# Attention's causal masks: for the first attention's maxima by powers of two in the spare rows of q and k, for the second's scores on small tiles of TensorE

## Chip, core and metric

The kernel runs on one core of a Trainium2 chip. The metric is device time in microseconds (us) of one execution, the median of several. The engines that matter are TensorE (PE, matrix products; PEld is its weight load), VectorE (DVE), ScalarE (ACT), GpSimd (POOL) and the DMA queues, of which SP issues most.

## The reference

Two transformer blocks over 8 batches of 256 tokens of 128 channels. Cut to what matters:

```python
x = layernorm(x + attn1(x))            # 16 query heads of 8, ONE key head and ONE value head of 8
x = layernorm(x + ffn(x))
# attn1: rope on q and k, att = q k^T / sqrt(8); att above the diagonal = -inf; softmax; @ v; @ Wo + bo
# ffn:   h = x + attn2(rmsnorm(x, g1));  return h + moe(rmsnorm(h, g2))
# attn2: 16 query heads of 64, 4 key/value heads of 64, rotary, scores masked by tril, softmax, @ v, @ wo
# moe:   router, top 2 of 8 experts of width 256, capacity n/8, the slots mixed by the softmaxed scores
```

Both attentions are causal within a batch: a query sees the keys at its own place and before it.

## The kernel before

A batch is two tiles of 128 tokens. Causal scores of a batch are three blocks of 128 keys by 128 queries: DIAG0 (keys of tile 0, queries of tile 0), OFF (keys 0, queries 1; nothing is masked) and DIAG1 (keys 1, queries 1). Each block is computed for all 16 heads in two halves of eight heads, so a batch has six "chunks" of 128 x 1024 scores, two PSUM banks each; exponentials are taken by ACT, one chunk at a time (L1949 for the first attention, L1958 for the second, about 1 us each).

The softmax is stabilised by each query's maximum. It is found by a second computation of the scores, queries on partitions: twelve banks `am0` to `am11` a batch for the first attention, `bm0` to `bm11` for the second, each reduced by a DVE instruction (L1375, `rmax_a` and `rmax`). `am0` to `am3` hold four heads by the 128 keys of tile 0, `am4` to `am11` two heads by all 256 keys. Each bank is filled by two products: a mask (the identity times `qmask`, `mask_rows`, L720, 512 or 256 columns) and the real product on top of it (L854 for `am`, L982 or L986 for `bm`, 512 columns). The negated maxima return to the real scores as one more row: row 24 (`NROW`) of each 32-row strip of the first attention's q (k has a one there), so that q and k take 25 of 32 rows there, and a tensor `nrow` for the second.

In the second attention's scores (`scores(s, pair)`, two chunks in four banks at a time), each bank is opened by one product of 128 rows: `add_row` (identity, first row all ones) or `top_row` (first row alone) times `nrow`, whose row 0 holds the negated maxima and whose other rows hold the mask (L961). Three products by 64-row halves for each of the banks follow (L972, 12 for a pair). The first attention's scores open a diagonal block otherwise: sixteen products of 32 x 32 tiles of the mask, four row groups by four column groups (L757), then four products on 25 rows, one in each row group (L762).

Work is a pipeline over steps `s` = -4 to 7. A step takes batch `s + AHEAD[stage]` through each stage: PA projects, rotates and transposes for the first attention (`turn_keys_a`, L836, is the transposes of its keys), MA takes its maxima, SA its scores and values, TA its output projection and norm, PB projects for the second attention, MB its maxima, SB its scores, TB its output. Steps -3, -2, 6 and 7 have programs of their own (`second_step`, `third_step`, `routing_step`, `last_step`); steps -1 to 5 share one; the experts come behind step 7. PE's products other than scores go through four PSUM banks `ps_r` in rotation, in the order written by hand in `ORDER` and `OPENING`: a product waits until the engine that empties its bank (DVE, ACT or POOL) is done with the fill four places before. Scores have four banks of their own, `ps_st`. A wait counts completions: `probs_b` counts the second attention's exps done.

## Time and profile before

| | us |
|---|---|
| median of 3 runs | 528.93 (528.9 to 529.56) |
| profiled execution | 529.01 |
| its span | 527.2 |
| mean granted clock of TensorE | 0.964 |
| PE busy | 459.5 (87%) |
| DVE busy | 367.2 (70%) |
| ACT busy | 233.3 (44%) |
| POOL busy | 162.6 (31%) |

The span runs from the first to the last instruction on the core; the execution's time holds some 1.8 us more around it. An engine's busy share is a mean over stages that differ, and a granted clock of 1.00 stands for TensorE's level of 2.4 GHz, about half of it for that of 1.2 GHz.

### The profile page before, as it was taken

The page shows a single profiled execution, that of the slowest core. Times are in us where ns is not written, and L with a number is a line of the kernel's source. Part 1 is how long each engine was busy: PE and PEld are TensorE (multiplying, and loading weights), DVE is VectorE, ACT ScalarE, POOL GpSimd, SP SyncE. Part 2 cuts the span into 40 slices and gives each one's busy share as a digit, 9 for nine tenths or more (in the row PEclk, how much of TensorE's full clock was granted, in tenths as well). Part 3 has the DMA queues.
Part 4 walks back from the last instruction along what each step waited for, and adds up shares of the span by engine and source line. Part 5 has one row for each costly group of instructions (what it writes and reads, how often), then busy time and mean ns, then how long its engine had stood idle before and what let it go on. Part 6 is the DMA issues. An engine that isn't in the chain of part 4 may idle for free.

```text
span 527.2 us, 8296 instructions
## 1 busy us (share of the span) xinstructions
PE 459.5 (87%) x2932; PEld 253.9 (48%) x2932; DVE 367.2 (70%) x1006; ACT 233.3 (44%) x448; POOL 162.6 (31%) x204
## 2 busy tenths in 40 slices
PE   3766876999999999999999999989988989889940
PEld 1423434445355645645563646446344636566630
DVE  3535688866877686788669777848974545765785
ACT  1252632565384267427543842654243241444532
POOL 5411040410243132315202430403413555043452
PEclk9989898999999999999999999999999899899985
DMA  6500000000002003000300030030071163023223
GB/s 210 201 2 2 1 2 1 1 1 2 2 19 65 2 3 82 2 2 2 82 2 2 13 71 2 3 81 2 2 218 24 34 163 103 1 61 113 62 72 99
DMA packets 19094, 23.93 MB, mean 45 GB/s; under 512 B 2630, under 2 KB 15374, under 8 KB 18158
## 3 DMA queue, kind: packets, MB, share of 16 engines
q1 hardware_dynamic: 15308, 18.29, 12.8%
q0 software_dynamic: 1648, 4.07, 2.7%
q10 hardware_dynamic: 2098, 1.05, 0.7%
q8 instruction: 24, 0.39, 0.3%
q14 instruction: 16, 0.13, 0.1%
HBM read 16.81 MB, written 6.28 MB: 44 GB/s over the span
## 4 chain that ended last, share of the span: by engine, by line
PE 71%; DVE 17%; ACT 5%; issue 3%; POOL 2%; DMA 1%; ACTq 1%; POOLq 0%; DVEq 0%
PE ps_r L1007 8%; PE ps_r L1031 7%; PE ps_st L972 7%; PE ps_r L720 6%; PE ps_r L877 5%; PE ps_st L1277 5%; PE ps_st L961 4%; PE ps_r L778 4%; PE ps_r L854 4%; PE ps_r L1020 4%; DVE rmax_a L1375 2%; PE ps_r L986 2%; PE ps_r L1297 2%; DVE rmax L1375 2%; ACT pt L1958 2%
## 5 line engine op out<-in xcount | busy, mean ns | idle before, releaser
L611 POOL TENSOR_TENSOR qkr<-qkr,prod 128x512 f32<-128x512 f32 (+1 forms) x48 | 52.3, 1095 | 176.2 <-DVE prod L1497 176.0
L1375 DVE TENSOR_REDUCE rmax_a<-ps_r 128x2 f32<-128x512 f32 (+1 forms) x96 | 63.0, 687 | 49.8 <-PE ps_r L854 49.8
L1375 DVE TENSOR_REDUCE rmax<-ps_r 128x2 f32<-128x512 f32 (+1 forms) x96 | 62.4, 684 | 17.2 <-PE ps_r L986 12.8
L720 PE MATMUL ps_r<-cbt 128*128 128x256 bf16 (+1 forms) x192 | 63.9, 333 | 5.3 <-ACT qbuf L2004 2.8
L1958 ACT ACTIVATE pt<-ps_st 128x1024 f32<-128x1024 f32 x48 | 47.0, 1020 | 35.8 <-PE ps_st L972 35.8
L648 POOL TENSOR_TENSOR oT<-pvb,oT 128x1024 f32<-128x1024 f32 x14 | 32.9, 2372 | 69.9 <-DMA oT<-inv_dram 69.9
L1949 ACT ACTIVATE pt<-ps_st 128x1024 f32<-128x1024 f32 x48 | 46.5, 1023 | 16.1 <-PE ps_st L762 15.9
L2037 ACT ACTIVATE pvb<-ps_r 128x512 f32<-128x512 f32 x32 | 19.0, 597 | 74.4 <-PE ps_r L1007 74.1
L1007 PE MATMUL ps_r<-pt,vb 128*64 128x512 f32 x192 | 48.2, 608 | 2.2 <-ACT pt L1958 2.0
L1031 PE MATMUL ps_r<-wqkv,xT_b 128*128 128x512 f32 x96 | 49.2, 618 | 0.8 <-DVE prod L1497 0.5
L720 PEld LDWEIGHTS ps_r<-cbt 128*128 128x128 bf16 x192 | 19.0, 99 | 53.4 <-issue 38.8
L854 PE MATMUL ps_r<-kq_a 128*128 128x512 f32 x84 | 43.3, 553 | 0.0
L972 PE MATMUL ps_st<-qbuf,kbuf 64*128 64x512 f32 x288 | 39.7, 407 | 0.0
L972 PEld LDWEIGHTS ps_st<-qbuf,kbuf 64*128 64x128 f32 x288 | 25.2, 184 | 14.4 <-issue 10.2
L1494 DVE TENSOR_TENSOR qkr<-ps_r,cft 128x512 f32<-128x512 f32 (+1 forms) x48 | 28.6, 595 | 1.3 <-PE ps_r L1031 1.3
L877 PE MATMUL ps_r<-wob,oT 128*128 128x128 f32 x224 | 28.7, 287 | 0.0
L877 PEld LDWEIGHTS ps_r<-wob,oT 128*128 128x128 f32 x224 | 27.8, 202 | 1.3 <-issue 1.2
L986 PE MATMUL ps_r<-kbuf,qbuf 128*128 128x512 f32 x64 | 27.2, 486 | 0.0
L778 PE MATMUL ps_r<-pt,va 128*32 128x512 f32 x192 | 23.9, 600 | 2.8 <-DVE kbuf L1514 2.0
L961 PE MATMUL ps_st<-nrow,cbt 128*128 128x512 bf16 x96 | 25.5, 387 | 0.1
L1031 PEld LDWEIGHTS ps_r<-wqkv,xT_b 128*128 128x128 f32 x96 | 17.7, 197 | 15.4 <-issue 11.6
L1040 PE MATMUL ps_r<-cft,qkr 128*128 128x128 f32 x160 | 23.1, 279 | 2.2 <-DVE prod L1497 1.1
(245 smaller groups left out, 860.5 us busy)
## 6 DMA issues: line engine op xcount, KB each, us to landing
oT<-inv_dram SPq DMA_DIRECT2D x14, 512.0 KB, 5.8
xs_dram<-pvb SPq DMA_DIRECT2D x1, 2048.0 KB
pt<-in_L_ffn_w SPq DMA_DIRECT2D x2, 1024.0 KB, 7.8
ys_dram<-qkr SPq DMA_DIRECT2D x14, 128.0 KB, 1.8
qkr<-xs_dram POOLq DMA_DIRECT2D x4, 256.0 KB, 3.9
x_all<-in_L_attn_x ACTq DMA_DIRECT2D x1, 896.0 KB, 7.2
pvb<-xs_dram POOLq DMA_DIRECT2D x3, 256.0 KB, 4.3
out<-x_all SPq DMA_DIRECT2D x1, 640.0 KB, 3.8
```

The lines of the kernel that those rows point to most:

```text
L611: nc.gpsimd.tensor_tensor(part, part, prod[:, (3 * t + i) % 2, 0:w], ALU.add).then_inc(add_in, 1)
L720: nc.tensor.matmul(o[:, :, P * (i >= 4):], ident_b, qmask.unsqueeze(1).broadcast_to([P, heads, P]), start=True, stop=False, skip_group_che ...
L778: mm = nc.tensor.matmul(o[RG * a:RG * (a + 1), :], va[n % 2][:, kt, :], pt_a(kind)[:, 4 * a:4 * a + 4, :], start=i == 0, stop=i == len(blo ...
L854: nc.tensor.matmul(o, q, k, start=False, stop=True, skip_group_check=True).then_inc(full, 1)
L877: mm = nc.tensor.matmul(o[:, 0:C], of, wob[:, j, :], start=j == 0, stop=j == H // 2 - 1)
L961: nc.tensor.matmul(o[b], top_row if kind == OFF else add_row, nrow[:, G * hk:G * (hk + 1), P * qt:P * (qt + 1)], start=True, stop=False)
L972: mm = nc.tensor.matmul(o[b], k, q, start=False, stop=ql, tile_position=(DB * b, 0))
L1007: mm = nc.tensor.matmul(o[DB * b:DB * (b + 1), :], vb[s % 2][:, kt, hk, :], pt_b(kind)[:, G * hk:G * (hk + 1), :], start=j == 0, stop=j == ...
L1031: nc.tensor.matmul(o, xT_b[:, P * t:P * (t + 1)], wqkv[:, 512 * i:512 * (i + 1)], start=True, stop=True).then_inc(full, 1)
L1375: nc.vector.tensor_reduce(heads_of(i), ps_r[:, b, :].rearrange("p (h k) -> p h k", h=4 if i < 4 else 2), AX.X, ALU.max).then_inc(free[b], 1)
L1949: nc.scalar.activation(pt_a(kind)[:, 8 * half:8 * half + 8, :], ps_st[:, c % 2, :, :].rearrange("p b (h t) -> p (b h) t", h=4), ACT.Exp, s ...
L1958: nc.scalar.activation(pt_b(kind)[:, 8 * half:8 * half + 8, :], ps_st[:, c % 2, :, :].rearrange("p b (h t) -> p (b h) t", h=4), ACT.Exp, s ...
```

## The change

It has three parts.

1. Maxima of the first attention. Rows 25 to 31 of each 32-row strip, which were zero, hold numbers: in q a power of two for each query's place, in k a negative power of two for each key's place, chosen so that the sum over the 28 spare rows is at most -2^23 for a key after its query, -1/8 at the same place and next to nothing before it (`mask_rows()`, now a table). The mask product is left out; a bank is one product. Keys are kept in 384 columns instead of 256: tile 0 with mask rows, tile 0 without, tile 1 with (`MASKED`, `CLEAR`). So the transposes of keys are three instead of two, and ACT's four key copies are 25 x 384 instead of 32 x 256. Scores use 25 rows as before.
2. Scores of the second attention. `nrow` holds maxima alone, the same in partitions 0, 32, 64 and 96. A pair is opened by `four_banks` (sixteen 32 x 32 products, diagonal blocks only), and four products of one row, in four row groups. The chunks go block by block, and a pair waits for all exps of the pair before (`2 * pair`) before its first product, where it waited for one exp ahead of each chunk. `values(2)` needs five exps instead of four. Steps 6 and 7 have `scores(2)` ahead of `values(2)`, and step 6 two maxima as well.
3. Start. SP brings a table of 156 columns (80 KB) ahead of two late biases; POOL, which cleared three tensors, waits for it (`mask_in`) and copies the rows into the q tensor and both key tensors. POOL's fill of `nrow` with the mask, and PE's wait for it, are gone.

```diff
-CHUNKS = [(DIAG0, 0), (DIAG0, 1), (OFF, 0), (DIAG1, 0), (OFF, 1), (DIAG1, 1)]
+KINDS = [DIAG0, OFF, DIAG1]
+CHUNKS = [(kind, half) for kind in KINDS for half in range(2)]
...
+def mask_rows():
+    u, v = np.zeros((4 * LATER, P)), np.zeros((4 * LATER, P))
+    for r in range((P + SPAN - 1) // SPAN):
+        for j in range(P - SPAN * r):
+            v[r, SPAN * r + j] = -2.0 ** (DROP * min(j, SPAN) - 3 - TOP)
+            if j < SPAN:
+                u[r, SPAN * r + j] = 2.0 ** (TOP - DROP * j)
...
+KEYS = 3 * P
+MASKED, CLEAR = slice(0, P), slice(P, KEYS)
+SPAN, DROP, TOP = 5, 26, 60
+LATER = 7
...
+            nc.sync.dma_start(pt[:, 1].rearrange("p h t -> p (h t)")[:, 0:P + 4 * LATER], cf[:, CF:]).then_inc(mask_in, 16)
             sp.wait_ge(prep, 1)
...
-            nc.gpsimd.memset(qz[:, :, :, :], 0.0)
-            nc.gpsimd.memset(kta[:, :, :].bitcast(F32), 0.0)
-            nc.gpsimd.memset(kta_1[:, :, :].bitcast(F32), 0.0).then_inc(blocks_zero, 1)
+            nc.gpsimd.memset(qz[:, :, :, 0:NROW + 1], 0.0)
+            pool.wait_ge(mask_in, 16)
+            nc.gpsimd.tensor_copy(qz[:, :, :, NROW + 1:].rearrange("p t (b a) r -> p (t b) a r", b=4),
+                                  u_rows.unsqueeze(1).broadcast_to([P, 4 * NT, 4, LATER]))
+            for keys in (kta, kta_1):
+                nc.gpsimd.memset(keys[:, :, P:2 * P].bitcast(F32), 0.0)
+                for lo in (0, 2 * P):
+                    ins = nc.gpsimd.tensor_copy(keys[:, :, lo:lo + P], v_rows.unsqueeze(1).broadcast_to([P, 4, P]))
+            ins.then_inc(blocks_zero, 1)
...
             def turn_keys_a(s):
-                for t in range(NT):
-                    mm = nc.tensor.transpose(o[:, P * t:P * (t + 1)], kz[:, t, 0:P], ident)
+                for i, t in enumerate((0, 0, 1)):
+                    mm = nc.tensor.transpose(o[:, P * i:P * (i + 1)], kz[:, t, 0:P], ident)
...
             def maxima_a(s, lo, hi):
-                    o = mask_rows(s, f"am{i}", i)
-                    q, k = (qs[:, i, 0:P], ks[:, :, 0:P]) if i < 4 else \
-                        (qs[:, (i - 4) // 2, P:], ks[:, 2 * (i % 2):2 * (i % 2) + 2, :])
-                    nc.tensor.matmul(o, q, k, start=False, stop=True, skip_group_check=True).then_inc(full, 1)
+                    o = fill(s, f"am{i}").rearrange("p (h k) -> p h k", h=4 if i < 4 else 2)
+                    q, k = (qs[:, i, 0:P], ks[:, :, MASKED]) if i < 4 else \
+                        (qs[:, (i - 4) // 2, P:], ks[:, 2 * (i % 2):2 * (i % 2) + 2, CLEAR])
+                    nc.tensor.matmul(o, q, k, start=True, stop=True).then_inc(full, 1)
...
             def scores(s, pair):
-                    if s or c > 1:
-                        pe.wait_ge(probs_b, E_B * s + (c - 1))
-                    for b in range(2):
-                        hk = 2 * half + b
-                        nc.tensor.matmul(o[b], top_row if kind == OFF else add_row,
-                                         nrow[:, G * hk:G * (hk + 1), P * qt:P * (qt + 1)], start=True, stop=False)
+                if s or pair:
+                    pe.wait_ge(probs_b, E_B * s + 2 * pair)
+                o = four_banks(kind)
+                for hk in range(HKV):
+                    nc.tensor.matmul(o[hk], ones_b[RG * hk:RG * hk + 1, :], nrow[RG * hk:RG * hk + 1, :, qq],
+                                     start=kind == OFF, stop=False, tile_position=(RG * hk, 0))
...
-                pe.wait_ge(probs_b, s * E_B + (1, 2, 4, NCH)[i])
+                pe.wait_ge(probs_b, s * E_B + (1, 2, NCH - 1, NCH)[i])
...
-                    strip = slice(RG * a, RG * (a + 1))
-                    ins = nc.scalar.activation(keys_a(s + AHEAD["PA"])[strip, a, :], ps_r[strip, b, 0:T], ACT.Copy)
+                    strip = slice(RG * a, RG * a + NROW + 1)
+                    ins = nc.scalar.activation(keys_a(s + AHEAD["PA"])[strip, a, :], ps_r[strip, b, 0:KEYS], ACT.Copy)
```

Where PE's program stands in a steady step (step 3 here; every step from 0 to 4 reads alike), from the second pair of score blocks to the third. Before: L961 opens a pair's banks, L972 are its products, L720 is a mask product ahead of a maximum of the second attention (L982, L986) or of the first (L854).

```order
L961 MATMUL ps_st<-nrow,cbt 128x512 x4
L972 MATMUL ps_st<-qbuf,kbuf 128x512 x12
L720 MATMUL ps_r<-cbt 128x2x128
L986 MATMUL ps_r<-kbuf,qbuf 128x512
L720 MATMUL ps_r<-cbt 128x2x128
L986 MATMUL ps_r<-kbuf,qbuf 128x512
L720 MATMUL ps_r<-cbt 128x2x128
L854 MATMUL ps_r<-kq_a 128x512
L720 MATMUL ps_r<-cbt 128x2x128
L854 MATMUL ps_r<-kq_a 128x512
L961 MATMUL ps_st<-nrow,cbt 128x512 x4
L972 MATMUL ps_st<-qbuf,kbuf 128x512 x12
```

After, the same place: L771 opens a diagonal block with the small tiles, L985 is the four products of one row, L993 the scores' products, L742 a mask product of the second attention's maxima (L1008), L881 a maximum of the first.

```order
L985 MATMUL ps_st<-nrow,cbt 128x512 x4
L993 MATMUL ps_st<-qbuf,kbuf 128x512 x12
L742 MATMUL ps_r<-cbt 128x2x128
L1008 MATMUL ps_r<-kbuf,qbuf 128x512
L742 MATMUL ps_r<-cbt 128x2x128
L1008 MATMUL ps_r<-kbuf,qbuf 128x512
L881 MATMUL ps_r<-kq_a 128x512 x2
L771 MATMUL ps_st<-cbt 32x512 x16
L985 MATMUL ps_st<-nrow,cbt 128x512 x4
L993 MATMUL ps_st<-qbuf,kbuf 128x512 x12
```

`am4` and `am5` lost the L720 ahead of them, so that they stand side by side; the opening of the second pair (an OFF block) is four one-row products, and the third pair (DIAG1) has sixteen small ones ahead of its four.

The routing step (step 6) on PE, from the second pair of scores. Before, L1007 (`values(2)`) stands ahead of the third pair:

```order
L720 MATMUL ps_r<-cbt 128x2x128
L986 MATMUL ps_r<-kbuf,qbuf 128x512
L720 MATMUL ps_r<-cbt 128x2x128
L986 MATMUL ps_r<-kbuf,qbuf 128x512
L1007 MATMUL ps_r<-pt,vb 64x512 x4
L961 MATMUL ps_st<-nrow,cbt 128x512 x4
L972 MATMUL ps_st<-qbuf,kbuf 128x512 x12
L720 MATMUL ps_r<-cbt 128x2x128
L986 MATMUL ps_r<-kbuf,qbuf 128x512
```

After, the third pair and two more maxima (L742 with L1008) stand ahead of `values(2)` (L1029):

```order
L742 MATMUL ps_r<-cbt 128x2x128
L1008 MATMUL ps_r<-kbuf,qbuf 128x512
L771 MATMUL ps_st<-cbt 32x512 x16
L985 MATMUL ps_st<-nrow,cbt 128x512 x4
L993 MATMUL ps_st<-qbuf,kbuf 128x512 x12
L742 MATMUL ps_r<-cbt 128x2x128
L1008 MATMUL ps_r<-kbuf,qbuf 128x512
L742 MATMUL ps_r<-cbt 128x2x128
L1008 MATMUL ps_r<-kbuf,qbuf 128x512
L1029 MATMUL ps_r<-pt,vb 64x512 x4
```

The third pair moved ahead of `values(2)`, with `bm6` and `bm7` behind it and still ahead of `values(2)`.

POOL at the program's start, between its first constants and its first rotation product. Before, `flat` is the q tensor (`qz`), `kq_a` and `qbuf` hold the first two key tensors:

```order
L581 MEMSET flat 128x1024
L582 MEMSET kq_a 128x1024
L583 MEMSET qbuf 128x1024
L585 MEMSET kz 128x2x4
L587 MEMSET va 128x2 x2
```

After, the rows come from `pt`, where SP's transfer put the table:

```order
L600 MEMSET flat 128x32x25
L602 COPY flat<-pt 128x32x7
L605 MEMSET kq_a 128x4x128
L607 CAST kq_a<-pt 128x4x128 x2
L605 MEMSET qbuf 128x4x128
L607 CAST qbuf<-pt 128x4x128 x2
L610 MEMSET kz 128x2x4
L612 MEMSET va 128x2 x2
```

Two clearings became one copy, two smaller clearings and four casts, and all of it from the copy on stands behind the transfer.

## Rows read from the trace of the kernel before

**Rows 1.** Windows by stage: length; busy PE, PEld, DVE, ACT, POOL; granted clock; DMA share; GB/s.
```profile
17.11:63.18 46.07, 33.62 (x217) 16.95 (x218) 25.65 (x61) 19.05 (x38) 5.55 (x13) 0.93 0.12 44
63.18:107.00 43.82, 35.02 (x223) 18.48 (x221) 39.01 (x99) 17.23 (x34) 14.40 (x15) 0.96 0.01 1
203.66:252.03 48.37, 48.10 (x330) 26.14 (x328) 36.97 (x96) 25.17 (x49) 14.21 (x16) 1.00 0.11 24
384.74:418.64 33.90, 29.51 (x181) 15.89 (x178) 20.71 (x66) 10.21 (x17) 9.30 (x7) 0.90 0.29 83
418.64:448.70 30.06, 27.45 (x175) 15.48 (x171) 14.77 (x38) 10.06 (x17) 17.39 (x24) 1.00 0.41 122
```

**Rows 2.** Waits of PE, 155.28 to 300.39: us in total, times, longest.
```profile
PE ps_r L1040 <- DVE kbuf L1514: 0.5, 3, 0.2
```

**Rows 3.** Timeline of PE, maxima: start, length, instruction.
```profile
208.45 0.39 PE L720 MATMUL ps_r<-cbt 128*128 128x512 bf16 x1
208.91 0.39 PE L720 MATMUL ps_r<-cbt 128*128 128x512 bf16 x1
...
217.29 0.28 PE L720 MATMUL ps_r<-cbt 128*128 128x256 bf16 x1
217.65 0.28 PE L720 MATMUL ps_r<-cbt 128*128 128x256 bf16 x1
```

**Rows 4.** Timeline of PE, products that open score banks, and transposes.
```profile
214.02 1.04 PE L961 MATMUL ps_st<-nrow,cbt 128*128 128x512 bf16 x4
214.99 1.65 PE L972 MATMUL ps_st<-qbuf,kbuf 64*128 64x512 f32 x12
...
230.25 0.27 PE L720 MATMUL ps_r<-cbt 128*128 128x256 bf16 x1
...
230.69 0.43 PE L757 MATMUL ps_st<-cbt 32*32 32x512 bf16 x16
231.05 0.51 PE L762 MATMUL ps_st<-kq_a 25*128 25x512 f32 x4
231.49 0.28 PE L720 MATMUL ps_r<-cbt 128*128 128x256 bf16 x1
...
250.01 1.09 PE L828 MATMUL ps_r<-cft,flat 128*128 128x128 f32 x8
```

**Rows 5.** Timeline of ACT: exps of a pair, copies of keys.
```profile
215.99 1.94 ACT L1958 ACTIVATE pt<-ps_st 128x1024 f32<-128x1024 f32 x2 [0.73 <-PE ps_st L972]
...
203.31 1.52 ACT L2004 ACTIVATE kq_a<-ps_r 32x256 fp32r<-32x256 f32 x4
```

**Rows 6.** Window of a stretch of the maxima (columns as in the first group).
```profile
212.97:221.25 8.28, 8.28 (x56) 5.14 (x56) 8.02 (x23) 4.25 (x10) 3.72 (x2) 1.00 0.01 2
```

**Rows 7.** Timelines at the start, and a transfer: instruction's line, KB, us to landing.
```profile
17.11 0.58 PE L720 MATMUL ps_r<-cbt 128*128 128x512 bf16 x1 [1.87 <-ACT kq_a L2004]
...
17.92 0.65 PE L720 MATMUL ps_r<-cbt 128*128 128x512 bf16 x1
...
18.16 0.69 DVE L1375 TENSOR_REDUCE rmax_a<-ps_r 128x4 f32<-128x512 f32 x1 [7.49 <-PE ps_r L854]
...
10.75 0.72 POOL L595 TENSOR_TENSOR flat<-qkr_a,hr 128x256 f32<-128x256 f32 x1 [5.39 <-DVE hr L1425]
...
cft<-in_table_f SPq DMA_DIRECT2D x1, 80.0 KB, 2.2
```

**Rows 8.** Timeline of PE in steps 6 and 7: idle ahead, and what ended it.
```profile
400.30 1.94 PE L1007 MATMUL ps_r<-pt,vb 128*64 128x512 f32 x8 [0.62 <-ACT pt L1958]
...
409.10 0.27 PE L994 MATMUL ps_r<-cft,rmax 128*32 128x128 f32 x1 [1.97 <-DVE rmax L1375]
...
430.31 1.94 PE L1007 MATMUL ps_r<-pt,vb 128*64 128x512 f32 x8 [1.43 <-ACT pt L1958]
...
436.15 1.08 PE L940 MATMUL ps_r<-pt,cft 128*64 128x512 f32 x4 [0.97 <-ACT pt L1958]
```

**Rows 9.** Window of PE's half-clock stretch in step 6 (columns as in the first group).
```profile
410.00:414.00 4.00, 4.00 (x24) 4.00 (x23) 3.47 (x18) 0.00 (x0) 1.19 (x1) 0.57 0.04 8
```

More of the change, by code:

```diff
@@ L64 @@
 BLOCKS = {DIAG0: (0, 0), OFF: (0, 1), DIAG1: (1, 1)}
-CHUNKS = [(DIAG0, 0), (DIAG0, 1), (OFF, 0), (DIAG1, 0), (OFF, 1), (DIAG1, 1)]
-KINDS_A = [DIAG0, OFF, DIAG1]
-CHUNKS_A = [(kind, half) for kind in KINDS_A for half in range(2)]
+KINDS = [DIAG0, OFF, DIAG1]
+CHUNKS = [(kind, half) for kind in KINDS for half in range(2)]
 NCH = len(CHUNKS)
@@ L186 @@
 CF = CF_PLACES + sum(COUNT)
-CB_ID, CB_ADD, CB_QMASK, CB_KMASK, CB_ONES, CB_TRI, CB_TOP = (P * i for i in range(7))
-CB_STRIPS = 7 * P
+CB_ID, CB_QMASK, CB_ONES, CB_TRI = (P * i for i in range(4))
+CB_STRIPS = 4 * P
 CB = CB_STRIPS + 4 * P
@@ L971, in scores @@
                             q = (qlo if ql else qhi)[u][rows, half::2, qq]
-                            mm = nc.tensor.matmul(o[b], k, q, start=False, stop=ql, tile_position=(DB * b, 0))
+                            mm = nc.tensor.matmul(o[2 * half + b], k, q, start=False, stop=ql,
+                                                  tile_position=(DB * b, 0))
                     mm.then_inc(sc_b, 1)
@@ L1113, in routing_step @@
                 maxima(s, 4, 6)
+                scores(s, 2)
+                maxima(s, 6, 8)
                 values(s, 2)
[L1115 to L1116 removed]
+                maxima(s, 8, 12)
                 max_rows(s)
@@ L1946, in exp_a @@
                 n = s + AHEAD["SA"]
-                kind, half = CHUNKS_A[c]
+                kind, half = CHUNKS[c]
                 act.wait_ge(sc_a, n * E_A + c + 1)
```

92 lines of the change are left out of this document (41 added, 51 removed).

## The prediction

> **What bounds the kernel now.** I began with the windows by stage [rows 1]. In the steady step from 203.66 to 252.03, one of five alike but for the first and last (steps 0 to 4), PE is busy 48.10 of 48.37 us at a granted clock of 1.00, while DVE has 36.97, ACT 25.17 and POOL 14.21. The waits of PE over three such steps come to 0.5 us in all [rows 2]. So what PE no longer has to do in a steady step shortens it, until another engine takes over. The stages around it differ: at the start PE is busy 33.62 of 46.07 us and then 35.02 of 43.82 beside a DVE at 39.01, and steps 6 and 7 have 29.51 of 33.90 and 27.45 of 30.06 [rows 1], with waits for exps and for reduces that can be named [rows 8]. There a removed product may give nothing.
>
> **The first attention's maxima.** A mask product and its real product with four heads repeat every 208.91 - 208.45 = 0.46 us; with two heads, where the mask has 256 columns, every 217.65 - 217.29 = 0.36 [rows 3]. So 256 columns are 0.10, 512 are 0.20, and 0.06 is left for two changes of weights. The real product alone has 512 columns and one change: 0.20 + 0.03 = 0.23, which is what I take. From below it is 0.20, from above 0.26 (the whole 0.06 stays). The far bound is 0.36: the trace has no such product alone, and if it lasts as long as the pair of two heads, only four banks gain. A step has four banks of the first kind and eight of the second: 4 x (0.46 - 0.23) + 8 x (0.36 - 0.23) = 1.96 us (1.6 to 2.3 by the near bounds, 0.4 by the far one). The values in the spare rows cost nothing: the product reads all 128 rows before and after.
>
> It costs one more transpose of keys: eight transposes take 1.09 [rows 4], some 0.11 each on PE. ACT's four copies grow from 256 to 384 columns: 1.52 for the four now [rows 5], 0.38 each, of which 256 columns at the rate of an exp (1024 in 0.97) are 0.24; half of that more is 0.12 each, so about 0.45 us in all. ACT has 23 us of a step to spare [rows 1] and the maxima wait behind other work of PE, so I cost it at nothing; without that cover it would be 0.45.
>
> **The second attention's score masks.** Now one 128-row product per bank, four in 214.99 - 214.02 = 0.97 us [rows 4], three times a step. A diagonal pair now pays the sixteen small tiles, 231.05 - 230.69 = 0.36, and four products of one row in four row groups. The nearest row to those is the four products on 25 rows, 231.49 - 231.05 = 0.44; entering small tiles costs the product before them 0.44 - 0.36 = 0.08 (230.25 to 230.69, where its kind takes 0.36) [rows 3, 4]. Sum 0.88: a gain of 0.09 each, twice. The off-diagonal pair pays only 0.44 + 0.08 = 0.52 and gains 0.45. A step gains about 0.61. The bounds of the four one-row products are 0.23 (all four stream together, as one of 512 columns) and 0.92 (one after the other); I take 0.44, since that row has the same place, columns and row groups.
>
> The Trainium skill, TensorEngine Tiling (Array Packing), Tiling Modes (Key Properties), says that changing the tiling mode drains TensorE, which speaks against this part: each pair now enters another mode. The trace agrees in sign: 0.08 ahead of the small tiles and 0.44 for a group that streams 0.20. The Trainium skill, TensorE: Matmul & The Clock Gate, Part 3 (Measured speedup vs the span model), has products packed in row groups last little longer than one; by that the group would be near the lower bound above and five steps 3.2 us shorter than in the sum, which is priced from rows as a rival below.
>
> **New waits in a steady step.** A pair needs all four banks, so it waits for the last exp of the pair before it. ACT starts two exps 1.00 after the first product of a pair (214.99 to 215.99) and needs 1.94 [rows 4, 5]: 2.94 from there, and about 0.52 more from the start of the off-diagonal pair's one-row products: 3.5 after the pair's start. PE's work in between is 0.52 + 1.6 (L972, less its overlap with the next) + two pairs of mask and maximum, 0.72, + two bare maxima, 0.46 = 3.3 [rows 3, 4]. So the third pair waits about 0.2 us, and behind it in PE's queue stands everything, the output projection first. The first pair's banks have long been free, and the second stands behind 3 us or more of maxima and values. I take +0.23.
>
> DVE is the next limit. In a stretch of maxima it is already busy 8.02 of 8.28 us [rows 6], because each bank of maxima is a reduce of 0.69 [rows 7]. PE can run ahead of DVE by the banks of its ring only, so bare maxima at 0.23 will fill the ring and wait there; but other products stand between them, and over the step DVE keeps 11.4 us free [rows 1]. I cost this at nothing in the forecast and as a rival below.
>
> A steady step then gains 1.96 + 0.61 - 0.11 - 0.23 = 2.23; five are 11.15.
>
> **Step 5** has no first attention left; its score masks gain 0.61, and the third pair, with no first-attention maxima to fill the time, waits some 0.36 longer: 0.25. **Step 6**: PE waits 0.62 for an exp ahead of `values(2)` and 1.97 for the last reduce of the `bm` [rows 8]. With the third pair and two maxima moved ahead of the values the first wait goes, and the reduces begin earlier; with 0.61 of masks that is 1.23, of which I take 1.2 (the rest waits for reduces). **Step 7** waits 1.43 and 0.97 for exps [rows 8]; the moved pair could give back 2.4, and the masks 0.61. But POOL is busy 17.39 of 30.06 there [rows 1] and the experts' slots hang on it; between 0 and 3.0 I take half, 1.45.
>
> **Start.** Maxima of batches 0 to 2 stand before step 0. The first bank comes about 0.6 later (a transpose at half clock, 0.2, and the copies, 0.45). Then pairs repeat every 17.92 - 17.11 = 0.81 now, and a bare maximum would be faster than a reduce of 0.69 [rows 7]; twelve banks at 0.12 less are 1.4, net 0.8. For batches 1 and 2 DVE paces already; of PE's 2 x 1.96 I take 0.7. Together 1.5. POOL's new work goes into its 5.39 us of idle time ahead of 10.75 [rows 7]: a copy of 224 elements and four casts of 512, at the 0.72 that a two-input operation on 256 takes there, are at most 0.72 + 4 x 1.44 = 6.5, from which the smaller clearings give some back. An 80 KB transfer of a table lands in 2.2 us [rows 7], and the new one stands on SP's queue right behind the first weights, so POOL waits little for it, and I cost this at nothing. Without that cover, at the full 6.5 and with the table 1.5 late, it is 6.5 + 1.5 - 5.39 = 2.6 lost; the other bound of the stage is 2.5 gained, 1.0 more of what PE saves in batches 1 and 2.
>
> **Sum.** 11.15 + 0.25 + 1.2 + 1.45 + 1.5 = 15.6. The profiled execution took 529.01, 0.1 above the median of 528.93: 529.01 - 15.6 = 513.4 us.
>
> **The rivals.** *More gain:* the one-row group takes 0.23, not 0.44: 0.21 + 0.21 + 0.21 = 0.63 a step, 3.2 in five; and the half-clock stretch of step 6, which follows PE's wait of 1.97 [rows 8, 9], goes with that wait. The stage's clock of 0.90 over 33.90 us [rows 1] is 3.4 us for two such stretches, 1.7 each: 513.4 - 3.2 - 1.7 = 508.5. For it: streaming; against: the 0.44. *DVE takes over:* if the stretch of 8.28 [rows 6] and those like it cannot shrink, only what lies ahead of them, the four 0.23 of `am0` to `am3`, is gained: 0.92 a step, 4.6 in five, 6.6 less: 520. *One-row products in series*, 0.92: 3 x 0.48 = 1.44 a step back, in eight steps 11.5: 524.9. *No effect*, since waits of the ring take all the gain: 529; PE's 48.10 of 48.37 speaks against it. *Slower:* the clock falls. A half-clock stretch costs 1.7; 15.6 + 1.06 of them, 10 stretches, are needed before it is slower than measurable; 13, two or three a step, give 513.4 + 22 = 535.5. For it: PE will now wait in each step, where now the clock is 1.00 throughout. Against: the stretches in the trace follow waits of near 2 us [rows 8, 9], and the new waits are of 0.2. The Trainium skill, TensorE: Matmul & The Clock Gate, HAM oscillation, tells of kernels whose waits throttle them again and again; the trace bears out one such stretch behind one long wait.
>
> **How the numbers follow.** Forecast 0.62, more gain 0.15, DVE 0.12, in series 0.05, no effect 0.02, clock 0.04. The range 506.5 to 520.5 holds the first three with the bounds of product and start, and leaves out 0.11. Differences under 0.2%, about 1 us, can't be told here. Faster: 0.62 + 0.15 + 0.12 + 0.05 = 0.94; within 0.2%: 0.02; slower: 0.04.
>
> **What would show it.** The steady period (from one first `bm` to the next) at 46.1; bare maxima 0.23 apart where the ring is free; 0.36 + 0.44 ahead of a diagonal pair's products; a wait of 0.2 at the third pair, and no long ones for DVE; a clock of 1.00 in the steady steps; the first `am` at about 17.7. The prediction is wrong if DVE's reduces end PE's waits in every step, if the one-row group lasts 0.9, if the new pair waits well over 0.5, or if the clock drops in the steady steps.

## The result, and the profile after

The changed kernel takes 524.87 us (median of 7 runs, 521.89 to 526.7) beside 528.9 of the kernel before (7 runs, 526.36 to 532.0): ratio 0.9918, interval 0.9892 to 0.9944. It is faster by 4 us, not by 15.6, and lies outside the range of 506.5 to 520.5. The profiled execution took 523.25 us, its span is 521.4 against 527.2.

Read from the first turned values of each step in both traces (the products of L791 before, L818 after, which open a step), the 5.8 us of the spans come from these places:

| from, to | before | after | change | forecast |
|---|---|---|---|---|
| start to the first maximum | 17.11 | 20.15 | +3.04 | +0.6 |
| first maximum to step -2 (at 50.07; 53.11) | 32.96 | 32.96 | 0.0 | -1.4 |
| steps -2 and -1 (to 110.02; 113.81) | 59.95 | 60.70 | +0.75 | -0.7 |
| steps 0 to 4 (to 346.73; 343.68) | 236.71 | 229.87 | -6.84 | -11.15 |
| step 5 to the end (527.2; 521.4) | 180.47 | 177.72 | -2.75 | -2.9 |

So the end came near its forecast in sum, though not in its parts; the steady steps gave 60% of theirs, and the start lost 3.8 us where 1.5 were to be gained. A steady step (from step 1's turned values at 156.09 to step 4's at 297.48) now takes 47.13 us instead of 48.37.

Windows of the changed kernel (columns as in [rows 1]): a steady step, the two long stretches of the start at TensorE's lower level, and steps 6 and 7.

```profile
204.10:251.19 47.09, 46.28 (x350) 25.22 (x348) 37.37 (x96) 25.73 (x49) 14.20 (x16) 1.00 0.11 25
31.31:44.97 13.66, 11.17 (x56) 5.76 (x60) 4.33 (x8) 8.01 (x13) 0.69 (x4) 0.50 0.01 1
51.79:62.03 10.24, 8.69 (x56) 6.10 (x60) 4.15 (x19) 4.50 (x12) 0.66 (x4) 0.50 0.01 2
381.69:410.86 29.17, 25.16 (x213) 13.47 (x212) 20.74 (x66) 10.11 (x16) 8.01 (x6) 1.00 0.34 94
410.86:442.02 31.16, 26.31 (x207) 15.45 (x204) 14.68 (x38) 10.16 (x17) 19.68 (x25) 1.00 0.45 122
```

PE is no longer busy throughout: 46.28 of 47.09, where it was 48.10 of 48.37 [rows 1]. Of its waits in three steady steps, those for L1040 [rows 2] are still there (now L1062), and two new ones stand above them, both for a reduce of VectorE:

```profile
PE ps_r L904 <- DVE rmax L1396: 1.0, 3, 0.3
PE ps_r L892 <- DVE rmax L1396: 0.6, 3, 0.2
PE ps_r L1062 <- DVE kbuf L1535: 0.5, 3, 0.2
```

Timeline of PE in the same step. L881 is a bare maximum of the first attention, L742 a mask product, L771 the small tiles, L985 the four one-row products, L993 the scores' products, L1004 the second attention's maxima.

```profile
204.13 0.59 PE L1004 MATMUL ps_r<-kbuf,qbuf 128*128 128x256 f32 x2
204.65 0.43 PE L771 MATMUL ps_st<-cbt 32*32 32x512 bf16 x16
205.02 0.39 PE L985 MATMUL ps_st<-nrow,cbt 1*128 1x512 bf16 x4
205.34 1.66 PE L993 MATMUL ps_st<-qbuf,kbuf 64*128 64x512 f32 x12
...
208.60 0.73 PE L881 MATMUL ps_r<-kq_a 128*128 128x512 f32 x2
209.17 0.39 PE L742 MATMUL ps_r<-cbt 128*128 128x512 bf16 x1
...
213.69 0.39 PE L985 MATMUL ps_st<-nrow,cbt 1*128 1x512 bf16 x4
214.02 1.66 PE L993 MATMUL ps_st<-qbuf,kbuf 64*128 64x512 f32 x12
...
226.46 0.50 PE L881 MATMUL ps_r<-kq_a 128*128 128x512 f32 x1
226.80 0.28 PE L742 MATMUL ps_r<-cbt 128*128 128x256 bf16 x1
```

The score masks did better than forecast: 205.34 - 204.65 = 0.69 us for a diagonal pair and 214.02 - 213.69 = 0.33 for the other, where each took 0.97 [rows 4]. The four one-row products take 0.32 to 0.33. Two bare maxima of four heads take 209.17 - 208.60 = 0.57 where two pairs took 2 x 0.46 [rows 3]; but the bare maximum of two heads at 226.46 takes 0.34 until the next product, and its pair took 0.36 [rows 3]. At the third pair two bare maxima open at 216.32 and the pair at 217.01:

```profile
216.32 0.63 PE L881 MATMUL ps_r<-kq_a 128*128 128x512 f32 x2
217.01 0.44 PE L771 MATMUL ps_st<-cbt 32*32 32x512 bf16 x16
```

The start. VectorE's first operation on the biases in the kernel before, and then, in the changed kernel, that operation, the transposes of q and the first maximum:

```profile
5.62 0.31 DVE L1361 CAST bias<-qkr 128x280 bf16<-128x280 f32 x1 [3.41 <-DMA qkr<-in_L_ffn_router_b]
```

```profile
8.10 0.88 DVE L1382 CAST bias<-qkr 128x280 bf16<-128x280 f32 x1 [5.90 <-DMA qkr<-in_L_ffn_router_b]
...
15.29 1.97 PE L855 MATMUL ps_r<-cft,flat 128*128 128x128 f32 x8 [6.43 <-POOL kz L628]
...
20.15 2.47 PE L881 MATMUL ps_r<-kq_a 128*128 128x512 f32 x5 [2.25 <-ACT kq_a L2025]
```

The second of the two late biases, for which VectorE waits, lands 2.5 us later, and with it comes the whole chain of VectorE, POOL and PE: the transposes start at 15.29 where they started at 12.84, 2.45 of the 3.04 us. The other 0.6 lie between the transposes and the first maximum, as forecast. POOL was not late: its copies and casts end at 8.8 and it then waits 4.4 us for VectorE.

From the first maximum to step -2, 32.96 us in both kernels, the granted clock is not the same, 0.95 before and 0.77 after:

```profile
17.11:50.07 32.96, 23.08 (x147) 11.00 (x147) 18.54 (x36) 10.55 (x19) 5.55 (x13) 0.95 0.17 60
```

```profile
20.15:53.11 32.96, 23.58 (x124) 11.98 (x124) 17.88 (x36) 11.55 (x19) 4.07 (x12) 0.77 0.13 46
```

The end. Step 5 takes 38.01 us in both kernels, step 6 29.17 instead of 33.90, step 7 31.16 instead of 30.06, and the experts 79.38 instead of 78.50. In step 7 PE now waits for the transfer that gathers the experts' slots:

```profile
428.77 0.44 PE L1273 MATMUL ps_r<-cft,qkr 128*128 128x128 f32 x2 [2.43 <-DMA qkr<-xs_dram]
```

Last, what stands behind the two new waits. Timelines of VectorE and POOL around 215 us, before and then after (L1337 and L1358 are the first operation of the norm's refinement, 128 x 4 elements, two inputs; L648 and L673 are POOL's weighing of values, two inputs):

```profile
215.36 1.35 DVE L1337 TENSOR_TENSOR root_a_a<-root_a_r 128x4 f32<-128x4 f32 x1
...
211.99 4.71 POOL L648 TENSOR_TENSOR oT<-pvb,oT 128x1024 f32<-128x1024 f32 x2 [10.41 <-DMA oT<-inv_dram]
```

```profile
214.94 1.80 DVE L1358 TENSOR_TENSOR root_a_a<-root_a_r 128x4 f32<-128x4 f32 x1
...
218.80 1.28 DVE L1396 TENSOR_REDUCE rmax<-ps_r 128x2 f32<-128x512 f32 x2
220.00 1.27 DVE L1396 TENSOR_REDUCE rmax_a<-ps_r 128x2 f32<-128x512 f32 x2
...
211.99 4.72 POOL L673 TENSOR_TENSOR oT<-pvb,oT 128x1024 f32<-128x1024 f32 x2 [10.10 <-DMA oT<-inv_dram]
...
219.53 0.28 PE L892 MATMUL ps_r<-cft,rmax_a 128*16 128x128 f32 x1 [0.16 <-DVE rmax L1396]
220.13 1.05 PE L904 MATMUL ps_r<-wob,oT 128*128 128x128 f32 x7 [0.32 <-DVE rmax L1396]
```

An operation on four elements a row takes 1.35 us before and 1.80 after, and both end at 216.7, where POOL's second instruction ends (211.99 + 4.7). VectorE came 0.4 earlier and was let through at the same time. Four reduces stand behind it, and PE's ring behind them.

### The profile page after: what moved, and what is told of

It is laid out like the page before. It is cut to its first block, busy times and chain, and to the rows that moved or that the text cites. A ratio compares the mean times of both kernels' runs of the same rounds, so it can differ in the third digit from the quotient of the medians.

```text
span 521.4 us, 8629 instructions
## 1 busy us (share of the span) xinstructions
PE 444.3 (85%) x3100; PEld 248.1 (48%) x3100; DVE 369.6 (71%) x1006; ACT 238.0 (46%) x448; POOL 161.6 (31%) x208
## 4 chain that ended last, share of the span: by engine, by line
PE 55%; DVE 24%; DMA 8%; issue 5%; ACT 4%; POOL 3%; SPq 1%; POOLq 0%; DVEq 0%; ACTq 0%
PE ps_r L1053 7%; PE ps_r L1029 7%; PE ps_st L1298 5%; PE ps_r L904 4%; PE ps_r L805 4%; PE ps_r L881 4%; DVE rmax L1396 3%; DMA xs_dram<-x_all,sidx 3%; PE ps_r L1042 3%; DVE rmax_a L1396 3%; PE ps_st L993 2%; DVE qbuf L1530 2%; PE ps_r L1318 2%; PE ps_r L855 2%; PE ps_st L789 2%
## 5 line engine op out<-in xcount | busy, mean ns | idle before, releaser
L673 POOL TENSOR_TENSOR oT<-pvb,oT 128x1024 f32<-128x1024 f32 x14 | 33.0, 2379 | 69.6 <-DMA oT<-inv_dram 69.6
L1053 PE MATMUL ps_r<-wqkv,xT_b 128*128 128x512 f32 x96 | 48.0, 605 | 1.0 <-DVE prod L1518 0.5
L1029 PE MATMUL ps_r<-pt,vb 128*64 128x512 f32 x192 | 48.2, 608 | 0.7 <-ACT pt L1979 0.5
L881 PE MATMUL ps_r<-kq_a 128*128 128x512 f32 x84 | 38.8, 515 | 5.0 <-ACT kq_a L2025 2.5
L993 PE MATMUL ps_st<-qbuf,kbuf 64*128 64x512 f32 x288 | 39.8, 408 | 0.0
L742 PE MATMUL ps_r<-cbt 128*128 128x256 bf16 (+1 forms) x96 | 30.4, 316 | 0.0
L993 PEld LDWEIGHTS ps_st<-qbuf,kbuf 64*128 64x128 f32 x288 | 25.2, 184 | 9.6 <-issue 5.4
L904 PE MATMUL ps_r<-wob,oT 128*128 128x128 f32 x224 | 27.5, 278 | 1.7 <-DVE rmax L1396 1.3
L904 PEld LDWEIGHTS ps_r<-wob,oT 128*128 128x128 f32 x224 | 26.2, 192 | 3.9 <-DVE rmax L1396 2.0
L881 PEld LDWEIGHTS ps_r<-kq_a 128*128 128x128 f32 x84 | 15.9, 199 | 23.6 <-issue 11.3
L805 PE MATMUL ps_r<-pt,va 128*32 128x512 f32 x192 | 25.0, 623 | 2.3 <-DVE kbuf L1535 2.0
L1008 PE MATMUL ps_r<-kbuf,qbuf 128*128 128x512 f32 x64 | 26.8, 478 | 0.0
L1062 PE MATMUL ps_r<-cft,qkr 128*128 128x128 f32 x160 | 23.0, 279 | 2.2 <-DVE prod L1518 1.1
L1530 DVE TENSOR_TENSOR qbuf<-ps_r,qbuf 128x512 fp32r<-128x512 f32 x32 | 20.6, 685 | 5.8 <-ACT qbuf L2076 5.8
```

The source lines that it names most:

```text
L673: ins = nc.gpsimd.tensor_tensor(oT[:, k], pvb[1 - u][:, k, :, :].rearrange("p t (g c) -> p t g c", g=G), oT[:, k], ALU.mult)
L805: mm = nc.tensor.matmul(o[RG * a:RG * (a + 1), :], va[n % 2][:, kt, :], pt_a(kind)[:, 4 * a:4 * a + 4, :], start=i == 0, stop=i == len(blo ...
L881: nc.tensor.matmul(o, q, k, start=True, stop=True).then_inc(full, 1)
L904: mm = nc.tensor.matmul(o[:, 0:C], of, wob[:, j, :], start=j == 0, stop=j == H // 2 - 1)
L993: mm = nc.tensor.matmul(o[2 * half + b], k, q, start=False, stop=ql, tile_position=(DB * b, 0))
L1029: mm = nc.tensor.matmul(o[DB * b:DB * (b + 1), :], vb[s % 2][:, kt, hk, :], pt_b(kind)[:, G * hk:G * (hk + 1), :], start=j == 0, stop=j == ...
```

## The experiments

Two theories of the missing gain. **Load:** a bare maximum isn't cheap, since the mask product had covered its weight load. **Hold:** bare maxima are as cheap as forecast, and VectorE, held behind POOL, takes the gain away. For the start: the late biases' transfer, or TensorE's lower clock under bare products. Periods are those of steps 1 to 3.

**masks_out**: the kernel before with the mask products left out.

```diff
-                    o = mask_rows(s, f"am{i}", i)
+                    o = fill(s, f"am{i}").rearrange("p (h k) -> p h k", h=4 if i < 4 else 2)
...
-                    nc.tensor.matmul(o, q, k, start=False, stop=True, skip_group_check=True).then_inc(full, 1)
+                    nc.tensor.matmul(o, q, k, start=True, stop=True).then_inc(full, 1)
```

> The kernel before, with the mask products of the first attention's maxima left out and nothing put in their place (the maxima are then taken over masked keys too; scores stay masked). No table, no third transpose, no new start, score masks as before. Theory A (a bare product with 32-bit weights must wait for its own weight load, which the mask product's columns covered before, so a mask product of 256 columns was nearly free): a steady step gains about 0.9 us, period 47.5, whole run 4 to 5 us shorter, about 524.5. Rival B (the forecast: a bare product costs 0.23 us and what it saves was lost elsewhere in the changed kernel): a steady step gains about 2.0, period 46.4, whole run near 518.5. Both: first maximum at 17.1 as before; if bare products alone make the clock fall in the start, its half-clock stretches grow from 10 us to about 24 here as well.

521.67 us beside 529.93, ratio 0.9858 (0.9818 to 0.9899). The period is 46.94, 47.21 and 47.59: a gain of 1.1 a step, near A in its number (bench decides on its reason). The first maximum comes at 17.11. Its start has 17 us of half clock ahead of 107 (10 before, 24 in the changed kernel), and step 0 begins at 108.24, 1.8 earlier than before: bare products alone don't lose the start.

**scores_only**: the changed kernel with its first part and the start taken back.

```diff
-KEYS = 3 * P
-MASKED, CLEAR = slice(0, P), slice(P, KEYS)
+KEYS = 2 * P
+MASKED, CLEAR = slice(0, P), slice(0, KEYS)
...
-                    o = fill(s, f"am{i}").rearrange("p (h k) -> p h k", h=4 if i < 4 else 2)
+                    o = mask_rows(s, f"am{i}", i)
```

> The changed kernel with its first part and the start taken back: mask products for the first attention's maxima, two key transposes, no table, but the second attention's score masks on small tiles and the new order of chunks. Theory A (score masks gave 0.9 us a step, by the rows of the changed kernel: opening 0.37 + 0.33 and 0.33 against 0.97): period 47.4, first maximum at 17.1, and the 2.9 us that steps 5 to 7 gained stay, so about 521.5. Rival B (the small tiles give what the forecast said, 0.4 net of the wait, and the rest of the 1.24 came from the maxima): period 48.0, about 524.

525.43, ratio 0.9910 (0.9877 to 0.9943); period 47.60, 47.78, 48.23. The gain is 0.5 a step, nearer to B, though the opening products themselves are as short as in the changed kernel. That they save 1.0 and the step 0.5 was the first sign that something else takes the rest.

**x_behind**: the changed kernel with ACT's 896 KB transfer of x behind the late biases.

```diff
-            nc.scalar.dma_start(x_all[:, NT:, :], x[1:].rearrange("b (t p) c -> p (b t) c", p=P)).then_inc(x_in, 16)
...
+                if s == FIRST:
+                    act.wait_ge(late_bias, 32)
+                    nc.scalar.dma_start(x_all[:, NT:, :],
+                                        x[1:].rearrange("b (t p) c -> p (b t) c", p=P)).then_inc(x_in, 16)
```

> The changed kernel with the 896 KB transfer of x (seven batches) issued behind the first transpose's copy and the landing of the late biases, nothing else. Theory A (the start is late because the table's issue moved the two late biases 0.46 us back on SP's queue, behind the packets of the x transfer, and they land at 8.0 instead of 5.5): biases land near 6.0, the first maximum comes at 18.2 instead of 20.2, the whole run about 2 us shorter, 522.9. Rival B (the start's end is set by half clock and by DVE, the first bank's time matters little, or the later x transfer delays something in its turn): no change, 524.9 or slower.

```profile
6.09 0.67 DVE L1382 CAST bias<-qkr 128x280 bf16<-128x280 f32 x1 [3.88 <-DMA qkr<-in_L_ffn_router_b]
...
18.81 2.47 PE L881 MATMUL ps_r<-kq_a 128*128 128x512 f32 x5 [2.25 <-ACT kq_a L2023]
```

522.13, ratio 0.9873 (0.9832 to 0.9914). The trace shows A for the start; the run time points the same way, but its interval overlaps the changed kernel's. The biases land near 6.0, so it was the x transfer, issued between, that held the second of them. The first maximum comes at 18.81 and not 18.2: VectorE's operations on the biases now run beside POOL's casts, and the CAST takes 0.67 and not 0.31. pool_pieces (below) confirms the cause without an edit of the start: there ACT issued the x transfer at 4.51 us instead of 4.21, VectorE began on the biases at 6.09, and the first maximum came at 18.81 as well.

**start_masks**: mask products kept for batches 0 to 2, on top of the rows.

```diff
+                    early = s + AHEAD["MA"] < 3
+                    o = mask_rows(s, f"am{i}", i) if early else \
...
+                    nc.tensor.matmul(o, q, k, start=not early, stop=True, skip_group_check=early).then_inc(full, 1)
```

> The changed kernel with the mask products kept ahead of the maxima of batches 0 to 2 (the start), on top of the rows with powers of two; steady steps as in the changed kernel. Theory A (with bare products TensorE is idle so much in the start, where DVE sets the pace, that its clock stays at the lower level longer, 24 us instead of 10): half-clock stretches ahead of 107 us fall back to about 10 us, the first two steps after the first take 59.9 us instead of 60.7, the run is 1 to 2 us shorter, 523.5. Rival B (clock set by something else; the products only add work): half-clock stretches as in the changed kernel, same time or up to 2 us longer, 525 to 527.

525.42, ratio 0.9900 (0.9859 to 0.9941): no gain over the changed kernel's 0.9918. Theory A falls as a remedy; the runs' times don't say how much the lower clock costs the start.

**bench**: repeated products by themselves.

```diff
+                    if s == 1 and i == 5:
+                        for kinds in ("N", "QN", "MQN", "Q", "MQ"):
+                            for _ in range(6):
+                                for kind in kinds:
...
```

> The changed kernel with a block of repeated products put ahead of one maximum (am5 of step 1, into the same bank, nothing that is used): six times N (a 128x128 product of fp32 weights, 128 columns), six times Q N (Q the bare maximum's product, 512 columns), six times M Q N (M the mask product of 256 columns), six Q, six M Q. Theory A (a bare product's own weight load is exposed among other products, and the mask product hid most of it): Q among N costs 0.30 to 0.34 and M Q among N about 0.36, so that the mask is worth under 0.06; Q after Q 0.23, M Q after M Q 0.36. Rival B (the forecast): Q costs 0.23 among N too, and M Q 0.36. Of the whole run this says nothing (some 8 us are added).

```profile
172.01 0.48 PE L890 MATMUL ps_r<-kq_a 128*128 128x512 f32 x1
172.32 0.38 PE L892 MATMUL ps_r<-wob 128*128 128x128 f32 x2
172.46 0.48 PE L890 MATMUL ps_r<-kq_a 128*128 128x512 f32 x1
...
174.38 0.48 PE L890 MATMUL ps_r<-kq_a 128*128 128x512 f32 x1
174.92 0.27 PE L886 MATMUL ps_r<-cbt 128*128 128x256 bf16 x1
174.95 0.48 PE L890 MATMUL ps_r<-kq_a 128*128 128x512 f32 x1
...
177.67 1.64 PE L890 MATMUL ps_r<-kq_a 128*128 128x512 f32 x6
179.15 0.28 PE L886 MATMUL ps_r<-cbt 128*128 128x256 bf16 x1
```

L890 is Q, L892 N (each N is two instructions, 0.11 apart), L886 M. Q N repeats every 172.46 - 172.01 = 0.45, of which N is 0.22: Q costs 0.23 there, as in a row ((179.15 - 177.67) / 6 = 0.25, with the change at its ends). M Q N repeats every 174.95 - 174.38 = 0.57, so the mask is worth 0.11. Theory A falls among full-array products; the forecast's 0.23 holds there.

**bench_tiles**: the same beside a product on 25 rows.

```diff
-                        for kinds in ("N", "QN", "MQN", "Q", "MQ"):
+                        for kinds in ("T", "TQ", "TMQ"):
```

> The changed kernel with another block of repeated products ahead of one maximum (am5 of step 1, same bank, unused): six times T (a product on 25 rows in one row group, 512 columns), six times T Q, six times T M Q (Q the bare maximum's product, M the mask product of 256 columns). The first block showed Q at 0.23 us beside full-array products and the mask worth 0.11 to 0.13. Theory A (beside small-tile products the bare product's weight load is exposed, and the mask hid it; five of the twelve maxima stand there): T Q less T is 0.30 to 0.36, and the mask is worth 0.05 or less there. Rival B (the shortfall of the twelve has another cause): T Q less T is 0.25 or less and the mask worth 0.10 or more.

```profile
172.57 0.51 PE L890 MATMUL ps_r<-kq_a 128*128 128x512 f32 x1
173.01 0.49 PE L892 MATMUL ps_r<-kq_a 25*128 25x512 f32 x1
173.43 0.50 PE L890 MATMUL ps_r<-kq_a 128*128 128x512 f32 x1
...
175.26 0.79 PE L890 MATMUL ps_r<-kq_a 128*128 128x512 f32 x1
...
176.71 0.80 PE L890 MATMUL ps_r<-kq_a 128*128 128x512 f32 x1
...
178.16 0.39 PE L886 MATMUL ps_r<-cbt 128*128 128x256 bf16 x1
...
179.63 0.39 PE L886 MATMUL ps_r<-cbt 128*128 128x256 bf16 x1
```

Here L892 is T. T Q repeats every 173.43 - 172.57 = 0.86, and T alone every 0.23: Q with the two changes of tiling costs 0.63, more than either theory had it. From 174.96 on the clock is at its lower level; there T Q repeats every 1.45 and T M Q every 1.47. A mask of 256 columns is worth 0.02 at half clock beside small tiles, so for the mask A holds, as far as the lower level shows: it lies almost wholly in the time that the change of tiling costs anyway. The Trainium skill, TensorEngine Tiling (Array Packing), Tiling Modes (Key Properties), has TensorE drain when the mode changes, and the trace agrees, at about 0.2 us a change ((0.86 - 0.23 - 0.23) / 2).

**reduces_first**: the changed kernel with one place of VectorE's order changed.

```diff
+                maxima(s, 4, 6)
+                own_maxima_a(s, 4, 6)
                 if "TA" in on:
                     layernorm_a(s)
                 if "PB" in on:
                     normed(n, x1_all[:, NT * n:NT * (n + 1), :])
-                maxima(s, 4, 6)
-                own_maxima_a(s, 4, 7)
+                own_maxima_a(s, 6, 7)
```

> The changed kernel with VectorE's order changed in one place: the four reduces of bm4, bm5, am4, am5 stand ahead of the first attention's norm (layernorm and the rms scale) instead of behind it. Theory A (in the steady step VectorE's first two-input operation of the norm is held until GpSimd's long two-input operation ends, 1.80 us for 128x4 elements, the four reduces stand behind it, and TensorE's waits of 0.16 and 0.32 at the ring come from there): these waits go, the period falls by 0.3 to 0.47, to about 46.7, the run by 2 us to 523. Rival B (VectorE is simply full in that stretch): the waits move elsewhere and the period stays at 47.1.

```profile
217.14 1.29 DVE L1396 TENSOR_REDUCE rmax<-ps_r 128x2 f32<-128x512 f32 x2 [1.12 <-PE ps_r L1008]
218.34 1.28 DVE L1396 TENSOR_REDUCE rmax_a<-ps_r 128x2 f32<-128x512 f32 x2
219.54 0.15 DVE L1358 TENSOR_TENSOR root_a_a<-root_a_r 128x4 f32<-128x4 f32 x1
...
220.29 0.28 PE L892 MATMUL ps_r<-cft,rmax_a 128*16 128x128 f32 x1
```

521.75, ratio 0.9831 (0.9797 to 0.9866): A, and more than it said. The held operation takes 0.15 us instead of 1.80, PE no longer waits at L892 and L904, and the period is 46.25, 46.25 and 46.24: 0.88 less than in the changed kernel, 2.12 less than before.

**before_reduces**: the same order in the kernel before.

> The kernel before with VectorE's order changed alone, as in the run with the reduces ahead of the norm. Theory A (VectorE's hold behind GpSimd only costs once TensorE is faster; in the kernel before TensorE waited 0.5 us in three steps): period 48.3 to 48.4, whole run within 1 us of before. Rival B (the order is better by itself, whatever the masks): period 47.5 or less, 4 us shorter.

531.01, ratio 1.0046 (1.0019 to 1.0074), periods 48.39, 48.38 and 48.40. In the steady steps the order is worth nothing without the change: A for the period, though its "within 1 us" missed. The run is slower by 2.4 us, since steps -1 and 0 take 77.4 us where they took 74.6.

**pool_pieces**: POOL's weighing cut into eight.

```diff
+                        for t in range(NT):
+                            for g in range(0, G, 2):
+                                part = pvb[1 - u][:, k, t, :].rearrange("p (g c) -> p g c", g=G)[:, g:g + 2]
+                                ins = nc.gpsimd.tensor_tensor(oT[:, k, t, g:g + 2], part, oT[:, k, t, g:g + 2],
+                                                              ALU.mult)
```

> The changed kernel, VectorE's order as it is, with GpSimd's weighing of the values (two two-input instructions of 1024 elements, 4.7 us) cut into eight of 256 elements. Theory A (VectorE's two-input operation is held until the instruction that GpSimd has running ends, and gets in between two of them): the hold of 1.80 us falls to 0.6 or less, the waits at the reduces go, period 46.3 to 46.6, run 2 to 3 us shorter. Rival B (VectorE is held for as long as GpSimd has such work at all, or by something else): the hold ends with GpSimd's last piece as before, period 47.1, same time.

```profile
214.02 0.29 DVE L1361 TENSOR_TENSOR root_a_a<-root_a_r 128x4 f32<-128x4 f32 x1
214.34 0.66 DVE L1363 TENSOR_TENSOR root_a_a<-root_a_a,root_a_v 128x4 f32<-128x4 f32 x1
...
211.49 5.57 POOL L676 TENSOR_TENSOR oT<-pvb,oT 128x256 f32<-128x256 f32 x8 [10.50 <-DMA oT<-inv_dram]
```

523.90, ratio 0.9924 (0.9893 to 0.9955), period 47.4: a miss in time, but it shows the hold. VectorE now gets in between two pieces (0.29), and then waits about one piece (5.57 / 8 = 0.70) at each of its next operations. The chain ends at much the same time.

**short_reduce**: the changed kernel with reduces over half of the keys of the first attention's maxima.

```diff
+                                            [:, :, 0:64 if i < 4 else 128], AX.X, ALU.max).then_inc(free[b], 1)
```

> The changed kernel with the reduces of the first attention's maxima taken over half of the keys only (64 of 128, 128 of 256; half of the maxima's input is left out), so that a reduce lasts about 0.42 instead of 0.69 us. Theory A (VectorE's reduces set the pace of the start, where bare products therefore gained nothing): the first step (from the first maximum to the first turned values, 33.0 us) shrinks by 3 us or more, the steady period by the 0.47 of TensorE's waits at most. Rival B (TensorE and its half clock set the start): the start shrinks by less than 1 us.

520.01, ratio 0.9791 (0.9741 to 0.9840). From the first reduce to step -2 it takes 49.85 - 20.49 = 29.4 us, where the changed kernel takes 53.11 - 20.95 = 32.2: 2.8 less, near A, with PE at its lower level for about as long (14 us of the stretch, 15 in the changed kernel). The period stays at 47.2. In the start VectorE's reduces set the pace.

**both_no_rows**: score masks on small tiles and bare maxima (over masked keys too), without table, third transpose and wider keys.

> Score masks on small tiles as in the changed kernel, and bare products for the first attention's maxima without the rows with powers of two (maxima over masked keys too): no table, two key transposes, keys of 256 columns, the start of the kernel before. Theory A (what the changed kernel lost beside its gain is the table's start, 3 us, the third transpose and the wider copies, and the waits at VectorE): first maximum at 17.1, steady period 46.9 to 47.0, whole run 4 us under the changed kernel, 520 to 521. Rival B (bare products and score masks together fill VectorE's ring, so nothing is left to gain): period 47.2 as with bare products alone, 521.5 or more.

521.03, ratio 0.9809 (0.9764 to 0.9853); periods 47.48, 47.20 and 47.32, first maximum at 17.11. The start gives the 3 us back; in the steady step A was wrong, PE waits 0.9 us a step at VectorE here too.

**best_rows** (the changed kernel with x_behind and reduces_first) and **best_bare** (both_no_rows with reduces_first):

> The changed kernel with both repairs, the reduces ahead of the norm and the x transfer behind the late biases. Theory A (the two losses are independent): period 46.25, first maximum at 18.8, about 1.3 under the run with the reduces first, 520.4. Rival B (an earlier start is eaten by half clock in the start): 521.7, as with the reduces first alone.

> Bare products without the rows of powers of two (maxima over masked keys too), score masks on small tiles, the start of the kernel before, and the reduces ahead of the norm. Theory A (what is left of the rows' cost is the third transpose and the start): period 46.1 to 46.2, first maximum at 17.1, some 4 us under bare products without the new order, 517. Rival B (with the new order TensorE alone bounds and the rest is noise): 519 to 520.

best_rows 520.45, ratio 0.9867 (0.9823 to 0.9910), period 46.27; best_bare 517.58, ratio 0.9801 (0.9768 to 0.9835), period 46.15. Periods and first maxima are A's in both. best_rows' ratio is not below that of reduces_first, so its earlier start isn't shown in run time. The third transpose and the wider copies cost the 0.12 between the two periods.

**rows_late** and **bare_late**: these two with the new order from step 1 on only.

```diff
+                if s > 0:
+                    maxima(s, 4, 6)
+                    own_maxima_a(s, 4, 6)
```

> The changed kernel with the x transfer behind the late biases and the reduces ahead of the norm from step 1 on only (up to step 0 the old order). Theory A (in steps -1 and 0 the new order costs what it gains later, since there TensorE waits for the norm and not for the reduces): steps -1 and 0 take 29.3 and 42.3 us instead of 31.4 and 43.6, later ones 46.25, run near 517. Rival B (those two steps differ by half clock from run to run): no gain over the same kernel with the new order everywhere, 520.

> Bare products without the rows (maxima over masked keys too), score masks on small tiles, the start of the kernel before, and the reduces ahead of the norm from step 1 on only. Theory A: steps -1 and 0 take 30.2 and 42.2 us instead of 31.3 and 43.5, later ones 46.15, run near 515. Rival B: no gain, 517.5.

rows_late 518.82, ratio 0.9809 (0.9768 to 0.9850); bare_late 516.04, ratio 0.9746 (0.9695 to 0.9797). Step 0 takes 42.28 and 42.17 us instead of 43.61 and 43.47 (A); step -1 takes 30.36 and 31.21 instead of 31.42 and 31.28, where A had 29.3 and 30.2: a miss. rows_late keeps the change's exact mask and beats both kernels, though it isn't clear of best_rows; bare_late, whose maxima take in masked keys, has the lowest median, not clear of best_bare.

## Why the prediction was wrong, step by step

- **PE bounds the steady step**: right before the change, and the step that failed is what was drawn from it, "I cost this at nothing" for VectorE. The sign that the prediction named for its being wrong came: VectorE's reduces end waits of PE in every step. It had 11.4 us free over a step, but not at the place where PE's ring asks for it. The rival *DVE takes over* had the place right (the stretch of 8.28 us [rows 6]) and 0.12 of the chance; its price, 1.3 us a step, was 0.88 as reduces_first shows. The reason it gave, reduces of 0.69, was a part of it: 1.80 us of the stretch is an operation of four elements that waits for POOL. The trace of the kernel before had it, 1.35 us for that operation ahead of the same four reduces, and I read busy time as work. The Trainium skill, SBUF — State Buffer, SBUF: two separate sides, states that VectorE (with two inputs) and GpSimd share a port pair by an exclusive lock for a whole instruction; the traces agree, 1.80 us against 0.15, and the hold falls to one piece where POOL's instruction is cut.
- **Bare maxima, 1.96 a step**: about 1.2, mis-sized, with the loss at the third pair already in it. The product costs 0.23 as taken (bench), beside full-array products. Where a maximum stands next to products of another tiling, as at 226.46, it gained 0.02 and not 0.13. The far bound of 0.36 for a product was near the truth there, and I had put it down to the product instead of its neighbours.
- **Score masks, 0.61** (its terms, 2 x 0.09 + 0.45, make 0.63): about 1.0. Diagonal 0.69 and off-diagonal 0.33 against 0.97, less twice 0.09 for entering (204.13 to 204.65, against 0.43 before). The one-row group was mis-sized: 0.33, halfway between the bounds of 0.23 and 0.44.
- **Transposes 0.11 and the wait at the third pair 0.23**: borne out in sum. The transposes and copies cost 0.12 (best_rows against best_bare), and the bare pair ahead of the third score pair takes 0.70 instead of 0.46, in reduces_first too. About 0.09 of these 0.24 is the entering of the small tiles, so some 0.15 is left for the wait.
- The two errors in PE's own work nearly cancel: 1.2 + 1.0 - 0.12 = 2.1, and with VectorE out of the way the step gained 2.12, where 2.23 was forecast. That it came so near is luck: one term was 0.76 too large, the other 0.4 too small.
- **Steps 5 to 7**: 2.75 against 2.9 in sum, by luck. Step 5 gained nothing (0.25 forecast), step 6 4.7 (1.2), step 7 lost 1.1 (1.45 to be gained), the experts lost 0.9. Step 6 has a granted clock of 1.00 instead of 0.90; its two half-clock stretches, 3.4 us by the first rival's sum, are gone. That rival had one of them go with PE's wait, but PE still waits 1.6 us there, and in other runs with the same order the step takes 29.2 to 31.6 us as its clock goes from 1.00 to 0.89: the cause is open. In step 7 the waits for exps became shorter (1.34 and 0.51 us, where they were 1.43 and 0.97), but the third pair's work used to stand ahead of the product at L1273, and PE now waits there 2.4 us.
- **Start, 1.5 gained**: 3.8 lost. The step that failed: "the new one stands on SP's queue right behind the first weights, ... and I cost this at nothing". The table did come in time (POOL was done at 8.8). But I counted what waits for the new transfer and not what stands behind it on SP's queue: the late biases, 0.46 us later in issue, and the second of them 2.5 us later in landing, behind the x transfer.
- **First step and the clock in the start**: from the first maximum to step -2 nothing was gained, 32.96 both times, for two reasons. Reduces set the pace (short_reduce), as I had it for batches 1 and 2 only. And the clock fell for longer: executions of a program that is the same up to there take 32.96 us at a granted clock of 0.77 (changed kernel), 32.71 at 0.79 (bench), 32.09 and 31.89 at 0.89 (pool_pieces, bench_tiles); both_no_rows and best_bare, one program there as well, take 31.25 at 0.89 and 32.20 at 0.77. So bare maxima did gain about 1 us there, and the lower clock took it back. Steps -2 and -1, 0.75 us longer in sum, go with the clock too: step -2 took 31.37 at 0.86 instead of 29.72 at 0.94, step -1 29.33 at 1.00 instead of 30.23 at 0.94. Why the clock fell for longer stays open.
- **The clock in the steady steps** stayed at 1.00, as forecast.

## What to carry to other kernels

Read long times of tiny operations as waits: an operation of four elements that took over a microsecond marked a resource that another engine held, and an engine's free time over a step says nothing about such a place. When a transfer is put into a queue, look at what stands behind it, and at which large transfer of another queue will now be in front of that. Price a removed product by its neighbours: beside a change of tiling it may have cost next to nothing.
